# Two graph layers on eight cores: GpSimd centres six tiles of the second layer, its masks and output sums move behind the first scores

### Which function is being tuned?

```python
h = relu(layernorm(x))                       # first layer
mi, mj = h @ Wi.T, h @ Wj.T
x = x + deg[:, None] * (mi + b) + adj @ mj   # deg = sum of a row of adj
h = relu(layernorm(x))                       # second layer
h = h @ W                                    # 1024 x 128
e = leaky_relu(h @ a0 + (h @ a1).T, 0.2) - 1e9 * (1 - adj)
x = x + concat([softmax(e) @ h, h])
```

### What was edited?

In the loop GpSimd subtracts the second layer's mean for tiles 0 to 5, and VectorE only for tiles 6 and 7; TensorE's transposes wait on GpSimd's semaphore for the six. GpSimd's masks leave the loop: rows 4 to 7 are made behind the first four scores, each when a score is ready, and row 2, which it made in the loop, goes to VectorE. VectorE makes the masks of rows 2 and 3, in tiles 3 and 5 of the loop. GpSimd's additions of `hh` follow in pairs, each pair behind a later score. The integer rows are loaded as 6, 7, 0, 1, 2, 3, 4, 5.

```diff
--- before.py
+++ after.py
@@ -19,10 +19,10 @@
 O_BANKS = 2
 ROW_BUFFERS = 4
 COUNTED = 2
-ROWS_IN = (6, 7, 4, 3, 0, 5, 1, 2)
+ROWS_IN = (6, 7, 0, 1, 2, 3, 4, 5)
 ACT_MASKS = {4: 0, 5: 1}
-POOL_MASKS = {1: 4, 2: 6, 3: 7, 4: 5, 7: 2}
-DVE_MASKS = {3: 3}
+DVE_MASKS = {3: 2, 5: 3}
+LATE_MASKS = {1: 4, 2: 5, 3: 6, 4: 7}
 X_LOADS = [(0, 1), (2, 3), (4, 5, 6, 7)]
 POOL_CENTERS = (4, 5, 6, 7)
 PAIRS = 4
@@ -146,6 +146,7 @@
         rstd_ready = [sem(f"rstd{n}_ready") for n in "12"]
         xn_ready = [sem(f"xn{n}_ready") for n in "12"]
         xn1_pool = sem("xn1_pool")
+        xn2_pool = sem("xn2_pool")
         t_done = [sem(f"t{n}_done") for n in "12"]
         h_hi_ready = sem("h_hi_ready")
         h_lo_ready = sem("h_lo_ready")
@@ -260,14 +261,26 @@
                 pool.tensor_tensor(xs[:, t, H:D], xs[:, t, H:D], hh[:, t, 0:H], ALU.add).then_inc(res_ready, 1)
 
 
+            def center2(t):
+
+                pool.tensor_scalar(xn[:, t, :], xs[:, t, :], moments[:, 1, t, 0:1], None,
+                                   ALU.subtract).then_inc(xn2_pool, 1)
+
             for t in range(T):
                 pool.wait_ge(moments_ready[1], t + 1)
                 pool.sem_inc(pool_passed)
+                if t < COUNTED_FROM:
+                    center2(t)
                 inverse_deviation(1, slice(t, t + 1), t + 1)
-                if t in POOL_MASKS:
-                    make_mask(POOL_MASKS[t])
+
+            for scored, t in LATE_MASKS.items():
+                pool.wait_ge(scores_ready, scored)
+                pool.sem_inc(pool_passed)
+                make_mask(t)
 
             for t in range(T):
+                if t % 2 == 0:
+                    pool.wait_ge(scores_ready, 5 + t // 2)
                 add_hh(t)
 
         @block.scalar
@@ -518,7 +531,6 @@
                 stats2(t)
                 if t + COUNTED >= COUNTED_FROM:
                     add_mi(t + COUNTED)
-                center2(t)
                 if t < K:
                     attention_sums(t)
                 if t in DVE_MASKS:
@@ -534,7 +546,7 @@
                 elif t in DVE_MASKS.values():
                     dve.wait_ge(mask_dve, list(DVE_MASKS.values()).index(t) + 1)
                 else:
-                    dve.wait_ge(mask_pool, list(POOL_MASKS.values()).index(t) + 1)
+                    dve.wait_ge(mask_pool, list(LATE_MASKS.values()).index(t) + 1)
 
             def score_rows(t, cols, lowest):
 
@@ -672,7 +684,10 @@
                 ins.then_inc(agg_done, 1)
 
             def transpose2(t):
-                pe.wait_ge(xn_ready[1], t + 1)
+                if t < COUNTED_FROM:
+                    pe.wait_ge(xn2_pool, t + 1)
+                else:
+                    pe.wait_ge(xn_ready[1], t - COUNTED_FROM + 1)
                 if t >= 2:
                     pe.wait_ge(h2_ready, t - 1)
                 transposes(t_bank[t % 2], [xn[:, t, P * k:P * k + P] for k in range(K)]).then_inc(t_done[1], 1)
```

### What does the profiler show before the change?

The page is one execution under the profiler, slowest core; times in us unless marked ns, Lnnn a source line. Parts: engine busy times, 40 slices in busy tenths (PEclk is TensorE's granted clock), DMA queues, the critical chain, the costliest instruction groups (busy, mean ns, idle before and its releaser), DMA issues.

```text
span 74.9 us, 1397 instructions; the slowest of 8 cores (72.9 to 74.9 us)
## 1 busy us (share of the span) xinstructions
PE 66.9 (89%) x465; PEld 56.1 (75%) x465; DVE 52.6 (70%) x132; ACT 48.4 (65%) x87; POOL 31.3 (42%) x55
## 2 busy tenths in 40 slices
PE   3995799798999999999999787968999999999960
PEld 1333488465889999999999664446899999999950
DVE  1009889853435699999999945699689999994410
ACT  3404517295999915999781593899999898863000
POOL 1003315999999043399993479990000000000000
DMA  0799999999999999998400000000000030210431
GB/s 0 124 361 234 282 278 280 341 269 337 339 308 332 324 321 352 332 306 256 190 22 0 4 0 0 0 0 0 0 9 0 8 132 0 93 47 0 140 114 35
DMA packets 4183, 11.56 MB, mean 154 GB/s; under 512 B 464, under 2 KB 976, under 8 KB 4176
## 3 DMA queue, kind: packets, MB, share of 16 engines
q1 hardware_dynamic: 4032, 11.41, 49.1%
q10 hardware_dynamic: 144, 0.07, 0.3%
HBM read 10.42 MB, written 1.05 MB: 153 GB/s over the span
## 4 chain that ended last, share of the span: by engine, by line
PE 63%; ACT 12%; DMA 6%; issue 6%; DVE 5%; POOL 4%; DVEq 0%; ACTq 0%; POOLq 0%
PE single L761 17%; PE single L670 10%; PE single L671 10%; PE pair L606 10%; DMA xs<-in_front 6%; PE pair L601 6%; POOL xn L239 4%; ACT adj_t_raw L380 3%; ACT adj_t_raw L337 3%; ACT hh L328 2%; DVE stats L403 2%; PE single L601 2%; PE single L651 2%; PE single L641 2%; ACT hT_hi L282 1%
## 5 line engine op out<-in xcount | busy, mean ns | idle before, releaser
L670 PE MATMUL single<-mj_hi,adjT 128*128 128x258 f32 (+1 forms) x64 | 16.1, 291 | 0.0
L761 PE MATMUL single<-hh,adj_t_raw 128*128 128x128 f32 x128 | 15.7, 276 | 0.1
L671 PE MATMUL single<-mj_lo,adjT 128*128 128x256 f32 x64 | 15.6, 282 | 0.0
L761 PEld LDWEIGHTS single<-hh,adj_t_raw 128*128 128x128 f32 x128 | 14.9, 192 | 0.3 <-DVE adj_t_raw L563 0.3
L542 DVE CUSTOM_DVE_ANT_0 adj_t_raw<-adj_t_raw,mask_raw 128x1024 f32<-128x1024 f32 (+1 forms) x9 | 11.0, 1226 | 2.5 <-ACT adj_t_raw L337 2.5
L670 PEld LDWEIGHTS single<-mj_hi,adjT 128*128 128x128 f32 x64 | 12.1, 189 | 0.2
L671 PEld LDWEIGHTS single<-mj_lo,adjT 128*128 128x128 f32 x64 | 12.1, 188 | 0.0
L218 POOL TENSOR_SCALAR rstd<-moments 128x1 f32<-128x1 f32 (+1 forms) x12 | 3.4, 284 | 15.4 <-DVE moments L407 15.0
L403 DVE BATCH_NORM_STATS2 stats<-xs 128x6 f32<-128x256 f32 x16 | 6.5, 422 | 4.6 <-DMA xs<-in_front 4.4
L606 PE MATMUL pair<-ident,adj_t_raw 128*128 128x128 f32 x64 | 8.7, 276 | 1.0 <-ACT adj_t_raw L377 0.5
L337 ACT ACTIVATE adj_t_raw<-n_bc,hh 128x1024 f32<-128x1024 f32 (+1 forms) x9 | 9.0, 1014 | 0.4 <-PE n_bc L693 0.4
(11 more groups left out here) (69 smaller groups left out, 108.1 us busy)
## 6 DMA issues: line engine op xcount, KB each, us to landing
adj_t_raw<-in_adj_t SPq DMA_DIRECT2D x8, 512.0 KB, 14.0
mask_raw<-in_adj SPq DMA_DIRECT2D x8, 512.0 KB, 20.2
out<-xs SPq DMA_DIRECT2D x3, 256.0 KB, 2.4
xs<-in_front SPq DMA_DIRECT2D x2, 256.0 KB, 5.2
wl_raw<-in_front SPq DMA_DIRECT2D x2, 256.0 KB, 4.7
xs<-in_front SPq DMA_DIRECT2D x1, 512.0 KB, 7.0
small<-in_front SPq DMA_DIRECT2D x1, 384.0 KB, 8.0
out<-xs SPq DMA_DIRECT2D x1, 128.0 KB, 2.0
```

What stands on the lines that cost most here:

```text
L670: nc.tensor.matmul(bank[:, 0:width], w, mj_hi[:, j, 0:width], start=j == 0, stop=False)
L671: ins = nc.tensor.matmul(bank[:, 0:D], w, mj_lo[:, j, :], start=False, stop=j == T - 1)
L761: ins = nc.tensor.matmul(o_bank[t % O_BANKS][:, 0:H], pT[t % 2][:, j, :], hh[:, j, 0:H], start=j == 0, stop=j == T - 1)
```

### What were the times without the change?

| what | before |
|---|---|
| median of 3 runs (lowest to highest) | 76.77 us (76.41 to 76.79) |
| profiled execution, its span | 77.06 us, 74.9 us |
| TensorE busy | 66.9 us (89%) |
| VectorE busy | 52.6 us (70%) |
| ScalarE busy | 48.4 us (65%) |
| GpSimd busy | 31.3 us (42%) |
| spans of the cores, granted clock | 72.9 to 74.9 us, 0.997 to 1.000 |
| addition of a tile on VectorE (line 504), undisturbed | 0.42 us |
| mask of a row on VectorE, on GpSimd | 0.68 us, 1.05 us |

### What was expected?

Two engines share the pace: TensorE's aggregation matmuls up to 41.03 us, then one long chain, with VectorE behind at tile 6. Gains 0.5 + 0.2 less 0.2 make 0.5 us, 76.27 us; expected 76.3, range 75.4 to 77.4.

### Faster or slower?

Change in run time: -1.4%.

| what | before | after |
|---|---|---|
| median time (lowest to highest) | 76.75 us (76.41 to 76.79, 4 runs) | 75.58 us (75.45 to 75.70, 4 runs) |
| ratio, 95% interval | | 0.9863 (0.9823 to 0.9902) |
| profiled execution, span of its slowest core | 77.06 us, 74.9 us | 75.70 us, 73.9 us |
| median span of its eight cores | 73.5 us | 73.6 us |
| VectorE busy, GpSimd busy | 52.6 us, 31.3 us | 49.0 us, 35.7 us |

The account below looks back on a forecast made before the run.

Parts of the forecast that it names:

- the wait is VectorE's subtraction for tile 6, made late by a mask beside an addition: Transpose of tile 6 starts at 42.38 us, waiting for VectorE's subtraction; a GpSimd mask stretched VectorE's addition to 1.29 us.
- 0.5 us at tile 6: On the chain: tile 6's transpose starts when TensorE is free, 41.88 us instead of 42.38, gaining 0.5 us.
- VectorE 0.5 us earlier at tile 6: VectorE, rid of six 0.35 us subtractions and a 0.87 us stretch, reaches tile 6 about 0.5 us earlier.
- a loss of 0.5: VectorE's new mask of tile 5 comes right behind a GpSimd subtraction and may lose 0.5 us.
- the unpriced wait for a row: VectorE's mask of tile 3 must wait for a row that now comes fifth; no size given.
- 0.2 us at the first scores from the output sums of GpSimd that lay beside them: First scores lose the output sums running beside them: 0.2 us gained.
- 0.2 us lost to GpSimd's masks beside the scores: GpSimd's masks now beside the scores may stretch tile 1's score to 2.2 us; with later brushes, 0.2 us lost.
- the case that the forecast warned of: Softmax masks and sums stall VectorE's scores or copies by up to 1 us each: about 77.6 us; slower given 0.22.

### Why was the prediction right, and where its sizes were off?

The forecast was 76.3 us, faster, with a range of 75.4 to 77.4; measured were 75.58 us against 76.75, ratio 0.9863 (0.9823 to 0.9902). The gain of 1.17 us is more than twice the 0.5 us forecast, and the time lies near the lower end of the range: the place and the cause were right, the size was not.

The main cause: the time is that of the slowest core, and on that core GpSimd's masks in the loop (the conversions of adjacency rows to 0 or -1e9) had made VectorE so late that the transpose of tile 6 started 1.40 us behind that of tile 5, where TensorE needs 0.66. After the change it is 0.67 us on every core. That is 0.73 us of the 1.04 by which the last result came earlier on the slowest core; 0.16 lies behind it, where the second half of the first score takes 0.69 us instead of 0.88, and 0.15 ahead of it, less than the cores of one execution differ there (tile 5's transpose starts at 39.74 to 40.98 us before). Moving only the mask of row 5 out of the loop of the kernel before gave 0.9916 (0.9886 to 0.9946). Giving VectorE back about 2.4 us of work in front of tile 6, in the kernel after, took the whole gain away and more, 1.0175 (1.0092 to 1.0259); in its profile VectorE also waited longer for a row, 1.65 to 2.91 us.

- **That the wait is VectorE's subtraction for tile 6, made late by a mask beside an addition: right.** The addition of tile 5 on VectorE went from 1.29 to 0.42 us on all cores. The Trainium skill, page "SBUF — State Buffer", section "Who interferes with whom", says that a VectorE instruction with two SBUF inputs contends with a GpSimd instruction that reads SBUF, and that one of a single SBUF input outside the two-port modes does not. The traces agree: the addition with two SBUF inputs is stretched to 1.29 us, and the statistics stay at 0.43 us beside a mask. The subtraction, of an operation that the same section counts among those that can take a two-port mode, is stretched from 0.35 to 1.15 us.
- **0.5 us at tile 6: the mis-sized term.** It measured 0.73 us. The forecast took TensorE as free at 41.88 us from the chain, by adding a modelled duration of 0.46 us to its start of 41.42; the pipelined matmuls let the next transpose in 0.66 us behind the last one, which could be read on the six cores of the same trace that were not late.
- **VectorE 0.5 us earlier at tile 6: far too little, and not the sum of its own terms.** It was 2.2 us earlier, 38.63 against 40.84 us. Six subtractions of 0.35 us and a stretch of 0.87, less a mask of 0.68 and a loss of 0.5, are 1.8 us; the unpriced wait for a row was the only thing left to bring that to 0.5. The forecast counted one stretch of 0.87 us, but the slowest core had three (0.33 and 0.80 us more at tile 3). The 0.5 us was charged to the new mask of tile 5 on VectorE, which took its undisturbed 0.69 us: there GpSimd's subtraction waited and took 1.57 us. The wait for the row, in tile 3, was 0.33 us on the slowest core after. Only 0.73 of the 2.2 us could count, since TensorE sets the pace from there.
- **0.2 us at the first scores from the output sums of GpSimd that lay beside them: right in size on the slowest core.** The second half of the first score went from 0.88 to 0.69 us. With the sums put back behind the loop it took 0.82 to 0.99 us, and the way to the end was mostly 0.13 us longer.
- **0.2 us lost to GpSimd's masks beside the scores: did not happen.** From the end of the first score to the last result both kernels take 24.53 us. The score of tile 1 took 1.23 us, less than the 1.53 before, and the two masks beside it 3.06 us together instead of 2.1: the score had started first, and GpSimd waited. The score of tile 2 grew from 1.22 to 1.42 us, hidden behind ScalarE. So the case that the forecast warned of, scores and copies stalled by up to 1 us and 77.6 us in all, did not come about: the output sums lie beside copies from PSUM, which kept their 0.68 and 1.22 us, and beside results; the score of tile 3 took 1.29 us and the later ones their 1.22.
- **What the forecast did not see: a large part of the gain belongs to the slowest core alone.** It read one core. In that execution six of eight cores had no late transpose at all, although each had the stretch of 0.87 us; their slack held it. The two late ones were those on which row 4 landed a microsecond later. Over the executions timed, the slowest core lay 0.72 to 0.74 us over the median core before, and 0.32 us after. That is about 0.4 us. The median core gained too: about 0.2 us on average with only the mask of row 5 out of the loop, and 0.4 us with all masks and sums moved and rows 2 and 3 loaded first, each against the kernel before on the same chip. Late transposes on more cores than the two of the profile would explain that; no trace of such an execution was kept, so it stays open.

What each part is worth is only partly additive. Moving the subtractions alone made the kernel slower, 1.0153 (1.0094 to 1.0211), because GpSimd then had 3 us of work for a tile in a loop of 2.6 us a tile, and on the slowest core a subtraction also stood behind a mask that waited 1.36 us for its row. Moving masks and output sums alone gave 0.993 (0.9893 to 0.9967), with VectorE waiting up to 1.1 us for row 2, which came fifth. The same with row 2 third gave 0.9888 (0.9857 to 0.9920), as much as the change within its error. So most of the gain needs no moved subtraction; the moved subtractions give VectorE the slack to sit out the wait for the row, which was 0.33 to 1.60 us on the eight cores of the profile after and made no transpose late there. Whether that leaves a few tenths to the subtractions themselves stays open, since 0.9888 and 0.9863 cannot be told apart.

### What carries over to other kernels?

Where the metric is the slowest of several cores, read the same two instructions on all cores before and after: in this kernel an engine with little slack turned scatter in DMA arrivals into late cores, and a change that gave it slack gained most on those cores. Work moved to GpSimd must fit its share of a tile's period together with what it already does there, and it did no harm here where VectorE was copying out of PSUM. A term of a forecast that ends in "the engine is free at" is read from the distance between the same instructions where nothing waits, not from modelled ends.

### What did the runs show of the hardware?

- Between GpSimd's masks and VectorE's operations with two SBUF inputs, the one that started first kept its length. In the kernel before, VectorE's addition started 0.03 us behind a mask and took 1.29 us while the mask kept its 1.05; after, a score that started 0.08 us ahead of a mask took its normal 1.23 us, and that mask and the next took 3.06 us together:

```profile
47.66 1.23 DVE L554 CUSTOM_DVE_ANT_0 adj_t_raw<-adj_t_raw,mask_raw 128x1024 f32<-128x1024 f32 x1
47.74 3.06 POOL L256 TENSOR_SCALAR mask_raw<-mask_raw 128x1024 f32<-128x1024 int32 x2 [4.39 <-DVE neg_max L594]
```

  The Trainium skill says on the page "SBUF — State Buffer", section "SBUF: two separate sides", that whichever starts first has the shared pair for the whole instruction while the other fully blocks. The trace agrees for these pairs.
- GpSimd's subtraction against a mask on VectorE did not follow that order. On core 3 after the change the subtraction started 0.52 us ahead of VectorE's mask, and yet it took 1.46 us instead of 0.93 while the mask kept its 0.70:

```profile
32.40 1.46 POOL L266 TENSOR_SCALAR xn<-xs,moments 128x256 f32<-128x256 f32 x1
32.92 0.70 DVE L527 TENSOR_SCALAR mask_raw<-mask_raw 128x1024 f32<-128x1024 int32 x1 [0.73 <-DMA mask_raw<-in_adj]
```

  Spans of GpSimd are rough, but its next instruction came late too, 1.55 us behind the start of this one, where 1.02 is usual. On cores 1, 2 and 5 it was the same with 0.32 to 0.41 us of lead. On core 0, with 0.58 us, the subtraction kept its 0.93 us and VectorE's mask took 0.89, and on core 7, with 0.13 us, both took longer, 1.27 and 0.89 us. Here the measurement differs from what the Trainium skill says in the section just named: the start that the profile shows does not tell who keeps its length beside a subtraction. At tile 5 too, on every core, the subtraction started about 0.16 us ahead of VectorE's mask, took 1.56 or 1.57 us and left the mask its 0.68 or 0.69; there an operation of VectorE with two SBUF inputs was still running when the subtraction started. The runs do not show what inside the subtraction decides it.
- GpSimd's subtraction of one value per partition from 256 columns took 0.93 us undisturbed, nearly as long as its mask of 1,024 columns with two constants (1.05 us). The runs do not show why. Moving six short operations of 0.35 us from VectorE thus cost GpSimd at least 5.6 us.
- The landing of one 512 KB row scattered between the cores of one execution. In the kernel before, the work that waited for row 4 began at 29.79 us of its core's span at the earliest and at 31.61 at the latest; in the kernel after, the wait for row 2 was 0.33 us on one core and 1.60 us on another.
